# The end of a transformer kernel: half columns of the last unit dealt by token half, three of eight stores moved to ScalarE's queue

## The edit

The first token half of the last unit is added by VectorE in all four columns; ScalarE with GpSimd now take columns 0 and 3 of the second half instead of the first. TensorE makes the second half's columns in the order 0, 3, 1, 2. The transposes of the first token half wait for VectorE's first four additions alone; those of the second half for the rest. The stores of tiles 1, 3 and 5 are issued by ScalarE, after its copies; SyncE issues the other five.

```diff
-        LAST_DOWN = (0, 1, 2, 3)
+        LAST_DOWN = ((0, 1, 2, 3), (0, 3, 1, 2))
...
             for t in range(T):
-                by_pool = sum(k <= t for k in OUT_POOL)
-                if t in OUT_POOL:
-                    sp.wait_ge(s_po, by_pool)
-                else:
-                    sp.wait_ge(s_add, DONE + t + 1 - by_pool)
-                sp.dma_start(out[t], resid[:, t, :]).then_inc(s_out, 16)
+                if t not in OUT_POOL:
+                    sp.wait_ge(s_add, DONE + t + 1 - sum(k <= t for k in OUT_POOL))
+                    sp.dma_start(out[t], resid[:, t, :]).then_inc(s_out, 16)
             sp.wait_ge(s_out, 16 * T)
...
-            for e, (h, c) in enumerate(((0, 0), (0, 3))):
+            for e, (h, c) in enumerate(((1, 0), (1, 3))):
                 last_added(e, h, c)
...
-            for e, (h, c) in enumerate(((0, 0), (0, 3))):
-                act.wait_ge(s_it, item(LAST, 13) + KT * h + LAST_DOWN.index(c) + 1)
+            for e, (h, c) in enumerate(((1, 0), (1, 3))):
+                act.wait_ge(s_it, item(LAST, 13) + KT * h + LAST_DOWN[h].index(c) + 1)
...
             for e, t in enumerate(OUT_POOL):
                 act.wait_ge(s_ot, t + 1)
                 act.activation(out_tmp(e), bank[out_bank(t)][:], ACT.Copy).then_inc(s_oc, 1)
+            for e, t in enumerate(OUT_POOL):
+                act.wait_ge(s_po, e + 1)
+                act.dma_start(out[t], resid[:, t, :]).then_inc(s_out, 16)
...
-            for h, c in ((0, 1), (0, 2), (1, 0), (1, 1), (1, 2), (1, 3)):
-                dve.wait_ge(s_it, item(LAST, 13) + KT * h + LAST_DOWN.index(c) + 1)
+            for h, c in ((0, 0), (0, 1), (0, 2), (0, 3), (1, 1), (1, 2)):
+                dve.wait_ge(s_it, item(LAST, 13) + KT * h + LAST_DOWN[h].index(c) + 1)
...
-                for c in LAST_DOWN:
+                for c in LAST_DOWN[h]:
...
                 if t % HALF == 0:
                     h = t // HALF
-                    pe.wait_ge(s_tv, by_vector(LAST, 8) + 1 + (2, 6)[h])
-                    pe.wait_ge(s_pa, LAST)
-                    pe.wait_ge(s_pb, LAST)
+                    pe.wait_ge(s_tv, by_vector(LAST, 8) + 1 + (4, 6)[h])
+                    if h == 1:
+                        pe.wait_ge(s_pa, LAST)
+                        pe.wait_ge(s_pb, LAST)
```

## The computation

```python
def _L1_ffn_ref(x, gate_w, gate_z, gate_s, up_w, up_z, up_s, down_w, down_z, down_s):
    # dequantize: (w - zeros) * scales, per group of 128 input rows
    gate_proj = dequantize(gate_w, gate_s, gate_z, GROUP_SIZE, dt)   # 512 x 1792
    up_proj = dequantize(up_w, up_s, up_z, GROUP_SIZE, dt)           # 512 x 1792
    down_proj = dequantize(down_w, down_s, down_z, GROUP_SIZE, dt)   # 1792 x 512
    gate = jax.nn.silu(jnp.dot(x, gate_proj))
    up = jnp.dot(x, up_proj)
    return jnp.dot(gate * up, down_proj)

x = x + _L1_ffn_ref(_layernorm(x, axis=-1), ...)
```

## Where the time went without the edit

| | before |
|---|---|
| median of 3 runs | 841.96 us (841.68 to 842.16) |
| the profiled execution's own time | 843.38 us |
| its span in the profile | 841.6 us |
| granted TensorE clock, mean | 0.998 |
| busy TensorE / VectorE / ScalarE / GpSimd | 98% / 67% / 63% / 65% |
| chain that ended last, by engine | PE 88%, DVE 5%, DMA 2%, ACT 2%, POOL 1% |

### Its profile

One profiled execution on the slowest core, in us unless ns is written; L12 is line 12 of the kernel. 1 busy time (PEld: TensorE's weight loads), 2 busy tenths in 40 slices (PEclk: granted clock), 3 DMA queues, 4 the chain that ended last, 5 costly groups with the idle time before them and its releaser, 6 DMA issues.

```text
span 841.6 us, 13331 instructions
## 1 busy us (share of the span) xinstructions
PE 820.7 (98%) x3952; PEld 674.8 (80%) x3952; DVE 560.9 (67%) x990; ACT 532.2 (63%) x1769; POOL 548.2 (65%) x554
## 2 busy tenths in 40 slices
PE   9999999999899999999999999999999999999995
PEld 7887887788788888888888888888877777777774
DVE  5516843343666666666666666666568899999996
ACT  4643641245677777777777777777577477667773
POOL 3432541322577777777777777777576268999996
PEclk9999999999999999999999999999999999999999
DMA  9412666104666666666667766667654023444302
GB/s 317 155 35 55 165 165 181 50 1 139 181 186 191 187 187 188 188 187 187 186 188 226 225 189 185 190 189 202 212 154 148 1 79 147 151 150 151 139 12 100
DMA packets 96037, 129.76 MB, mean 154 GB/s; under 512 B 25757, under 2 KB 68637, under 8 KB 95966
## 3 DMA queue, kind: packets, MB, share of 16 engines
q1 hardware_dynamic: 95966, 128.92, 51.4%
HBM read 89.82 MB, written 39.06 MB: 153 GB/s over the span
## 4 chain that ended last, share of the span: by engine, by line
PE 88%; DVE 5%; DMA 2%; ACT 2%; issue 1%; POOL 1%; SPq 0%; POOLq 0%; ACTq 0%; DVEq 0%
PE pair L1631 20%; PE pair L1633 20%; PE pair L1632 20%; PE pair L1794 9%; PE pair L1795 8%; PE pair L1888 6%; PE pair L1653 1%; DMA land<-block_bounce 1%; DVE kv L1497 1%; PE pair L1695 1%; PE pair L1746 1%; PE pair L1751 1%; PE pair L1723 1%; ACT prob L998 1%; DVE kv L1239 1%
## 5 line engine op out<-in xcount | busy, mean ns | idle before, releaser
L1631 PE MATMUL pair<-split,xnT_hi 128*128 128x512 f32 x288 | 113.3, 393 | 0.3 <-issue 0.3
L1633 PE MATMUL pair<-split,xnT_lo 128*128 128x512 f32 x288 | 112.1, 389 | 0.0
L1632 PE MATMUL pair<-split,xnT_hi 128*128 128x512 f32 x288 | 112.1, 389 | 0.0
L977 ACT ACTIVATE headT<-land,wqk 128x512 f32<-128x512 f32 x62 | 44.9, 724 | 96.3 <-DMA land<-block_bounce 81.6
L1631 PE MATMUL pair<-split,aoT_hi 128*128 128x512 f32 x244 | 95.7, 392 | 0.5 <-DVE resid L1431 0.5
L1633 PE MATMUL pair<-split,aoT_lo 128*128 128x512 f32 x244 | 95.2, 390 | 0.0
L1632 PE MATMUL pair<-split,aoT_hi 128*128 128x512 f32 x244 | 94.9, 389 | 0.0
L1794 PE MATMUL pair<-xnT_hi,split 128*128 128x512 f32 x224 | 90.8, 405 | 2.0 <-DVE kv L1552 1.2
L998 ACT ACTIVATE prob<-pair,nmax 128x128 f32<-128x128 f32 x244 | 85.8, 362 | 8.8 <-DVE nmax L1409 8.1
L1795 PE MATMUL pair<-xnT_lo,split 128*128 128x512 f32 x224 | 87.6, 391 | 0.0
L753 POOL TENSOR_TENSOR prob<-prob,rinv 128x512 f32<-128x512 f32 x61 | 63.5, 1041 | 35.6 <-DVE rinv L1379 35.6
(11 more groups left out here) (190 smaller groups left out, 2137.8 us busy)
## 6 DMA issues: line engine op xcount, KB each, us to landing
block_bounce<-tb SPq DMA_DIRECT2D x244, 128.0 KB, 2.3
land<-block_bounce SPq DMA_DIRECT2D x61, 512.0 KB, 3.6
raw<-in_wqo_dram SPq DMA_DIRECT2D x62, 256.0 KB, 3.1
kv<-in_ffn_w_dram SPq DMA_DIRECT2D x14, 768.0 KB, 4.4
kv<-in_ffn_z_dram SPq DMA_DIRECT2D x14, 768.0 KB, 5.7
kv<-key_bounce SPq DMA_DIRECT2D x32, 128.0 KB, 3.0
key_bounce<-tb SPq DMA_DIRECT2D x44, 64.0 KB, 2.2
resid<-in_x_dram SPq DMA_DIRECT2D x2, 1024.0 KB, 8.7
```

The source lines that it names most:

```text
L1631: pe.matmul(dst, l_hi, r_hi, start=first, stop=False)
L1632: pe.matmul(dst, l_hi, r_lo, start=False, stop=False)
L1633: return pe.matmul(dst, l_lo, r_hi, start=False, stop=last)
```

## Measured

New time over old: 0.9979, so close to no change.

The kernel takes 840.31 us after the change (median of 19 runs, 839.08 to 840.79), against 841.73 us before (median of 19 runs, 840.91 to 842.83). The ratio is 0.9979, with a 95% interval of 0.9973 to 0.9985: 0.21% or about 1.8 us faster by the ratio, 1.42 us by the two medians. The forecast was 840.4 us.

A forecast was written before the change was run, and what follows sets the result against it. The last 15 us were taken as bound first by the half columns needed before the transposes, then by the stores' bandwidth. 0.7 + 1.0 us, less a little for gaps, gave 841.96 - 1.6 = 840.4 us, range 839.6 to 841.3.

The forecast's parts named there:

- The sum of 1.6 us: Last 15 us: 0.7 us plus 1.0 us, minus a little for gaps between the first stores, taken off 841.96 us.
- the earlier start: Final stores: VectorE free for the first output tile at 831.15 instead of 831.92, first store issued about 0.7 us earlier.
- the closed hole: Final stores: nearly a microsecond's standstill, second store waiting for GpSimd's slow tile, goes; eight in a row, 1.0 us gained.
- The feared loss: Final stores: two queues share transfers badly, 376 to about 270 GB/s, eight stores 7.8 us, about 842.7 us; slower 0.05.

## Afterwards

### Why the prediction was right

The kernel became faster by 0.21%, and the main cause is the dealing by token half. It let the transposes begin 1.39 us earlier, and with them the additions and the stores of a stage that ends in a block of stores bound by their rate. In the old queue seven of the eight stores stood behind GpSimd's first tile, and the dealing alone let that store be issued 1.37 us earlier. With the dealing alone, and all eight stores still in one queue in their old order, the time from VectorE's first half column to the end fell from 14.52 to 13.08 us (ratio of times 0.9985, interval 0.9976 to 0.9994); with the whole change it fell to 12.83 us. The moved stores alone made it 14.10 us, with a ratio of 0.9994 (0.9985 to 1.0004) that can't be told from one. The prediction gave a chance of 0.50 to a change within 0.2% and 0.45 to a larger gain; the measured gain, 0.15% to 0.27% by its interval, lies on that border and doesn't decide between them.

Point by point, with times counted from VectorE's first half column:

- The transposes were said to begin about 1.4 us earlier, because VectorE has the first token half's four columns ready after 4 x 0.67 us: they began at 2.78 us instead of 4.17, 1.39 us earlier.
- GpSimd's two half columns were said to start at 1.8 us, and TensorE not to stall at the second half: they started at 1.91 us, and the 32 transposes took 3.73 us against 3.69 before.
- The first store was said to be issued about 0.7 us earlier: it was 0.89 us (4.67 instead of 5.56). VectorE's first addition of an output tile was put where its six half columns end, 4.07 us, and started at 3.96. GpSimd's last addition was said to end 1.2 to 1.3 us earlier, and ended 1.36 us earlier, at 8.32 us.
- The stores were said to run as one block of 5.4 us from 5.5 to 10.9 us, at the rate of before. The trace has one block from about 5.5 to 11.0 us: the transfers begin in the slice from 831.13 us, half full, and end in the one from 836.53 us, so 2.10 MB took 5.5 us, 380 GB/s.
- That the rate of the stores, and not the last tile, sets the end was an inference, for the chain of waits ends with GpSimd. It is now shown for the whole change: with half of each store left out, the last tile was ready at the same 8.32 us, and the tail fell by another 1.82 us to 11.01. It also shows how near the other bound lies: with the bytes halved, the last tile sets the end. In the kernel before that bound was nearer still. There GpSimd's last tile was stored with two more behind it in the queue, and by an estimate from the issue (9.70 us), 0.85 us to the first bytes and three transfers of 0.69 us up to 12.9 us, it came only 0.3 us before its turn. With the whole change, where it is issued at 8.35 us and moves last, the same estimate gives 1.1 us.
- The sum of 1.6 us (1.7 less a little for gaps) compares with 1.69 us by the two tails, 1.42 by the medians and 1.8 by the ratio. The terms are less exact than their sum, and that the sum came out is in part luck: two deviations cancelled. The transfers ended about 1.9 us earlier rather than 1.7 (12.9 to 11.0 us), because their start moved by 0.9 us and not by 0.7; and from their end to the end of the span it took 1.8 us instead of 1.6. The prediction had also read the rate too favourably: it put 0.67 us for each store beside 376 GB/s, but 256 KB at that rate take 0.70 us, and the transfers of the kernel before ended at about 840.0 us and not at 839.7. The closing time was 1.5 and 1.7 us with one queue and 1.8 with the moved stores alone. Whether a second queue lengthens it stays open; it is one profile of each.
- The two terms were given as 0.7 us for the earlier start and 1.0 us for the closed hole. As credits to the two halves of the change they can't be read so: the dealing alone already shortens the hole to half a microsecond, since the tile that the second store waits for comes 1.36 us earlier too. The moved stores are worth 0.25 us of tail on top of the dealing, and 0.42 us without it, from one profile each. By the end of the last full-rate transfers it is 0.5 and 0.6 us (11.55 to 11.0 with the dealing, 12.9 to 12.3 without), so the two halves of the change all but add up; part of the tail is taken back by the closing time, which isn't explained. The timed runs don't separate the whole change from the dealing alone (0.9979 and 0.9985, with overlapping intervals).
- The feared loss, two queues that share the transfers at a worse rate, didn't come: 370 to 395 GB/s in every full slice from two queues, within the 357 to 400 that one queue showed before. With the dealing kept and all stores in one queue, in the order in which the tiles come ready, the tail was 12.74 us and the ratio 0.9982 (0.9973 to 0.9991), the same within what can be measured. The second queue is not needed for the gain. That the order of the stores closes the hole is seen in the profiles; the timed runs can't tell the two orders in one queue apart (0.9982 and 0.9985). The Trainium skill, "DMA: Bandwidth & Descriptors", section "Issuing engines are not separate DMA queues", says that transfers started by several engines run on the same 16 DMA engines, and that issuing from several saves only the time that it takes to issue. This case's traces agree: 5.5 us for the eight stores either way.

### What to carry to other kernels

Where a kernel ends in a block of stores that fills the DMA engines, count the end as the start of the first store, plus bytes over rate, plus holes; an earlier last tile gains nothing by itself as long as the transfers before it in the block still run when it comes ready, as here with the whole change. Deal the work so that the first pieces of output are complete early, and issue the stores in the order of readiness before thinking of a second queue: here both ended the transfers at 11.0 us. To judge a change of one or two microseconds at the end, compare tails from a common instruction: here the spans differed by 3.0 us and the tails by 1.69.

### What the runs showed of the hardware

- Stores from SBUF to HBM ran at 380 GB/s over the whole block (2.10 MB in 5.5 us), at 2 KB in each packet. The Trainium skill, "DMA: Bandwidth & Descriptors", section "Specifications", puts a core's HBM limit at about 358 GB/s, which it works out as one of two cores' shares of the 716 GB/s of a stack. The measurement is 6% above that share, and it decides: for this program, which runs on one core, the share was no ceiling.
- The first bytes moved about 0.85 us after the start of the first issue (830.44 to 831.3 us), and the store that landed soonest did so 2.0 us after its issue.
- Halving the bytes of a store didn't quite halve its time: stores of 128 KB moved at 328 to 348 GB/s in four full slices in a row, against 380 over the block of those of 256 KB. By these rates one takes 0.39 us against 0.69 (an estimate).
- The common part of the program varied: the mark stood between 825.77 and 827.09 us in six profiles of the same work, a spread of 1.3 us beside a gain of 1.7. Where that time goes wasn't examined.
